# Second and fourth graph layer: natural column order, count blocks stationary in the second layer, seven buffers in the fourth

### What does this kernel compute?

```python
def layernorm_relu(x):
    return jnp.maximum(_layernorm(x), 0.0)

# second layer (edge_index = [src, dst]): row = src, col = dst
row, col = edge_index
deg = segment_sum(ones, row, n)
base = Xv @ W1.T + deg[:, None] * relu(w4)[None, :] @ W3.T
emb = 0
for _ in range(4):                       # the first turn gives relu(base)
    neigh = segment_sum(emb[col], row, n)
    emb = relu(base + neigh @ W2.T)

# fourth layer: self loops are added to row and col
norm = deg_inv_sqrt[row] * deg_inv_sqrt[col]
for _ in range(2):
    h = segment_sum(norm[:, None] * h[row], col, n)
out = relu(h @ W.T + b)
```

### What does the change do?

`A` is written with its columns in natural order: `item_columns` now splits a source into `hi = source // 392` and `lo = source % 392` (by arithmetic in floats; two more VectorE steps over 128 x 2432 elements). `AT` then has its rows in natural order as well, and the way of `E3` through DRAM before each hop goes.

The second layer reads `A` by groups of 7 node tiles of columns (896 columns, 1792 B of each row), with seven buffers of 7 row tiles each. A 128 x 128 block of `A` is stationary and the 192 columns of `E3` move. Seven node tiles of results share four PSUM banks, two to a bank, with a second set of four banks for the next group. The parts are summed, transposed, multiplied by `W2`, added to `base` and split for the next pass (into the other one of two `E3`) by group, between the matmuls of the next group. The first seven loads are issued beside the layer norm.

The fourth layer has seven buffers and seven PSUM banks, its first loads are issued beside the layer norm, and the loads of the second hop in the last turn of the first. What follows a hop is done by pieces of seven node tiles.

The diff; runs of removed lines that stand in full in the functions above are cut.

```diff
@@ -49,6 +49,9 @@
 ZR = (EP + NP) * D // (P * ZW * ZB)
 BN_EPS = 1e-5
 OUTSIDE = 1.0e6
+ROUND = 1.5 * 2.0 ** 23
+PT7 = 7
+PIECE = NT // PT7
 class Names:
@@ -1390,7 +1393,7 @@
         win = st.sb("win", [P, IT])
         dr = st.sb("dr", [P, IT, P + 2], I32)
         sr = st.sb("sr", [P, IT, P], I32)
-        hi = st.sb("hi", [P, IT, P], I32)
+        hi = st.sb("hi", [P, IT, P])
         rkr = st.sb("rkr", [P, IT, P])
         lor = st.sb("lor", [P, IT, P])
         cur, near = (st.sb(k, [P, IT * P]) for k in ("cur", "near"))
@@ -1458,9 +1461,13 @@
             def _(dve):
                 v = nc.vector
                 step = InOrder(dve, s_d, IT + 7)
-                step(v.tensor_scalar(hi[:, :, :], sr[:, :, :], HI - 1, None, ALU.bitwise_and))
-                step(v.tensor_scalar(sr[:, :, :], sr[:, :, :], 4, None, ALU.logical_shift_right))
                 step(v.tensor_copy(lor[:, :, :], sr[:, :, :]))
+                step(v.tensor_scalar(hi[:, :, :], lor[:, :, :], -(LO - 1) / 2.0, 1.0 / LO, ALU.add, ALU.mult))
+                step(v.tensor_scalar(hi[:, :, :], hi[:, :, :], ROUND, None, ALU.add))
+                step(v.tensor_scalar(hi[:, :, :], hi[:, :, :], -ROUND, None, ALU.add))
+                step(v.scalar_tensor_tensor(out=lor[:, :, :], in0=hi[:, :, :], scalar=-float(LO), in1=lor[:, :, :],
+                                            op0=ALU.mult, op1=ALU.add))
                 step(v.scalar_tensor_tensor(out=rkr[:, :, :], in0=dr[:, :, 2:P + 2], scalar=float(HI), in1=hi[:, :, :],
                                             op0=ALU.mult, op1=ALU.add))
                 step(v.scalar_tensor_tensor(out=rkr[:, :, :], in0=spread(win[:, :].unsqueeze(2), [P, IT, P]),
@@ -1491,7 +1498,7 @@
             @block.tensor
             def _(pe):
                 for k, a in enumerate((rkr, lor)):
-                    pe.wait_ge(s_d, IT + 7 + 6)
+                    pe.wait_ge(s_d, IT + 7 + 8)
                     for n, r in enumerate(range(0, IT, 4)):
                         if k * 5 + n >= 2:
                             pe.wait_ge(s_tc, k * 5 + n - 1)
@@ -1512,15 +1519,24 @@
 def layer1(nc, g):
-    PASSES = 3
-    R = 7
-    HB = 8
+    PASSES, GR = 3, NT // PIECE
+    CW = PIECE * P
     with Stage(nc, "l1") as st:
         base = st.sb("base", [P, NT, D])
+        a = [st.sb(f"a{c}", [P, PIECE, CW], BF16) for c in range(GR)]
+        s_in, s_used = ([st.sem(f"{k}{c}") for c in range(GR)] for k in ("in", "used"))
+        Acols = g.A[0:NP * HI, :].rearrange("(n h) l -> n (h l)", h=HI).rearrange("(t p) k -> p t k", p=P)
         with Stage(nc, "l1n") as sn:
             s_ln, s_act, s_h = sn.sem("ln"), sn.sem("act"), sn.sem("h")
             with sn.block() as block:
                 layernorm_relu(nc, g, sn, block, s_ln, s_act, s_h)
+                @block.sync
+                def _(sp):
+                    for c in range(GR):
+                        sp.dma_start(a[c][:, :, :], Acols[:, c * PIECE:(c + 1) * PIECE, 0:CW]).then_inc(s_in[c], 16)
         node_product(nc, g, "l1b", [g.h], g.d["L1_W1T"], base)
         with Stage(nc, "l1v") as sn:
             w4 = sn.sb("w4", [D, 1])
@@ -1556,108 +1572,124 @@
                     nc.tensor.matmul(pv[:, 0:D], spread(w4[:, :], [D, P]), w3[:, :], start=True, stop=True)\
                         .then_inc(s_m, 1)
...
+        E3 = [st.sb(f"E3{k}", [P, NT, 3 * D], BF16) for k in range(2)]
+        r, emb, sm = (st.sb(k, [P, PIECE, D]) for k in ("r", "emb", "sm"))
+        sT = st.sb("sT", [D, CW])
+        w2 = st.sb("w2", [D, D])
+        pn = [[st.ps(f"pn{k}_{b}", [P, 512]) for b in range(4)] for k in range(2)]
+        s_c, s_d, s_sm, s_t, s_tc, s_nm, s_add, s_go = (st.sem(k) for k in
+                                                        ("c", "d", "sm", "t", "tc", "nm", "add", "go"))
+        STEP = 6
+        MORE = STEP * GR
+        def known(n, under):
+            return isinstance(n, int) and n < under
+        def groups(eng, p, body):
+            body(p * GR, p % 2, True)
+            def turn(i):
+                for k in range(2):
+                    body(i * 2 + (p * GR + 1 + k), (p + 1 + k) % 2, False)
+            repeat(eng, (GR - 1) // 2, turn)
         with st.block() as block:
             @block.sync
             def _(sp):
-                sp.dma_start(w2[:, :], g.d["L1_W2T2"]).then_inc(s_c, 16)
+                sp.dma_start(w2[:, :], g.d["L1_W2T2"][0:D, :]).then_inc(s_c, 16)
+                def load(n, col):
+                    for c in range(GR):
+                        sp.wait_ge(s_used[c], n)
+                        sp.dma_start(a[c][:, :, :], Acols[:, c * PIECE:(c + 1) * PIECE, bass.ds(col, CW)])\
+                            .then_inc(s_in[c], 16)
+                for p in range(PASSES):
+                    if p:
+                        load(p * GR, 0)
+                    with sp.Fori(1, GR) as i:
+                        load(i + p * GR, i * CW)
                 sp.wait_ge(s_c, 16)
...
             @block.tensor
             def _(pe):
...
+                def transposes(n, k):
+                    pe.wait_ge(s_sm, n + 1)
+                    pe.sem_inc(s_go, 1)
+                    for q in range(PIECE):
+                        mm = nc.tensor.transpose(pn[k][q // 4][0:D, q % 4 * P:(q % 4 + 1) * P], sm[:, q, :],
+                                                 g.ident[:, :])
+                    mm.then_inc(s_t, 1)
+                def products(n, k):
+                    pe.wait_ge(s_tc, n + 1)
+                    for q in range(PIECE):
+                        mm = nc.tensor.matmul(pn[k][2][:, q * D:(q + 1) * D], sT[:, q * P:(q + 1) * P], w2[:, :],
+                                              start=True, stop=True)
+                    mm.then_inc(s_nm, 1)
                 pe.wait_ge(s_c, 16)
...
+                for p in range(PASSES):
+                    def body(n, k, first):
+                        if not known(n, 2):
+                            pe.wait_ge(s_add, n - 1)
+                        for c in range(GR):
+                            pe.wait_ge(s_in[c], n * 16 + 16)
+                            if first:
+                                pe.wait_ge(s_d, MORE * p + STEP * (c + 1))
+                            for t in range(PIECE):
+                                for q in range(PIECE):
+                                    mm = nc.tensor.matmul(pn[k][q // 2][:, q % 2 * 3 * D:(q % 2 + 1) * 3 * D],
+                                                          a[c][:, t, q * P:(q + 1) * P], E3[p % 2][:, c * PIECE + t, :],
+                                                          start=c + t == 0 and q % 2 == 0, stop=c + t == GR + PIECE - 2,
+                                                          skip_group_check=True)
+                            mm.then_inc(s_used[c], 1)
+                            if c == 0 and not known(n, 1):
+                                transposes(n - 1, 1 - k)
+                            if c == 2 and not known(n, 1):
+                                products(n - 1, 1 - k)
+                    groups(pe, p, body)
+                transposes(PASSES * GR - 1, (PASSES - 1) % 2)
+                products(PASSES * GR - 1, (PASSES - 1) % 2)
             @block.vector
             def _(dve):
-                step = InOrder(dve, s_e)
-                step(nc.vector.memset(E3[:, :, 3 * D:4 * D], 0.0))
-                step(nc.vector.tensor_scalar(emb[:, :, :], base[:, :, :], 0.0, None, ALU.max))
+                v = nc.vector
+                step = InOrder(dve, s_d)
+                for i in range(GR):
+                    step(v.tensor_scalar(emb[:, :, :], piece(base, i), 0.0, None, ALU.max))
+                    split_piece(v, step, emb[:, :, :], E3[0], i, r)
                 for p in range(PASSES):
...
+                    def body(n, k, first):
+                        i = n - p * GR
+                        dve.wait_ge(s_used[GR - 1], n + 1)
+                        for b in range(3):
+                            v.tensor_reduce(sm[:, 2 * b:2 * b + 2, :],
+                                            pn[k][b][:, 0:6 * D].rearrange("p (q k d) -> p q d k", q=2, k=3), AX_X, ALU.add)
+                        v.tensor_reduce(sm[:, 6, :], pn[k][3][:, 0:3 * D].rearrange("p (k d) -> p d k", k=3), AX_X,
+                                        ALU.add).then_inc(s_sm, 1)
+                        dve.wait_ge(s_t, n + 1)
+                        v.tensor_copy(sT[:, 0:4 * P], pn[k][0][0:D, 0:4 * P])
+                        v.tensor_copy(sT[:, 4 * P:CW], pn[k][1][0:D, 0:3 * P]).then_inc(s_tc, 1)
+                        dve.wait_ge(s_nm, n + 1)
+                        v.tensor_tensor(emb[:, :, :], pn[k][2][:, 0:PIECE * D].rearrange("p (t d) -> p t d", d=D),
+                                        piece(base, i), ALU.add).then_inc(s_add, 1)
+                        dve.wait_ge(s_add, n + 1)
+                        if p + 1 < PASSES:
+                            step = InOrder(dve, s_d, n * STEP + MORE)
```

(189 more changed lines are left out.)

### Where does the old version spend its time?

The page is one execution under the profiler, slowest core; times in us unless marked ns, Lnnn a source line. Parts: engine busy times, 40 slices in busy tenths (PEclk is TensorE's granted clock), DMA queues, the critical chain, the costliest instruction groups (busy, mean ns, idle before and its releaser), DMA issues. The chain is left out here.

```text
span 7605.2 us, 111259 instructions
## 1 busy us (share of the span) xinstructions
PE 5193.9 (68%) x32496; PEld 4104.9 (54%) x32496; DVE 3059.2 (40%) x3604; ACT 1808.3 (24%) x3868; POOL 3961.1 (52%) x3496
## 2 busy tenths in 40 slices
PE   0132888888888888606988967777777777515566
PEld 0131555555555555404555557777777777515566
DVE  2585777777777777533011021111111111130101
ACT  0001454554554545300000002222222222100000
POOL 0273888888888888640000027777777777630000
PEclk9955888888888888757988965555555555558888
DMA  7012555555555555404877936666666666507675
GB/s 291 19 37 73 139 151 148 146 153 144 149 156 143 153 145 147 109 19 157 287 232 232 295 108 196 206 192 208 193 206 195 204 198 202 143 14 240 208 255 184
DMA packets 585295, 1269.32 MB, mean 167 GB/s; under 512 B 188701, under 2 KB 354334, under 8 KB 559464
## 3 DMA queue, kind: packets, MB, share of 16 engines
q1 hardware_dynamic: 306856, 735.61, 30.4%
q10 hardware_dynamic: 166656, 412.78, 16.0%
q0 software_dynamic: 111424, 117.64, 8.1%
HBM read 931.07 MB, written 491.89 MB: 187 GB/s over the span
## 5 line engine op out<-in xcount | busy, mean ns | idle before, releaser
L559 POOL DMA_INDIRECT att_gl<-tab_l,att_ix x1568 | 1966.5, 1254 | 487.7 <-issue 463.4
L1032 POOL DMA_INDIRECT sum_gl<-tab_l,sum_ixs x1568 | 1558.7, 994 | 560.4 <-issue 495.9
L799 ACT ACTIVATE att_acc<-att_pc 128x392 bf16<-128x392 f32 x2352 | 1085.6, 496 | 1422.3 <-PE att_pc L578 1270.6
L575 PE MATMUL att_pc<-att_ohl,att_ohv 128*128 128x392 bf16 x2352 | 859.0, 365 | 291.3 <-DVE att_ohl L674 290.9
L986 PE MATMUL sum_pm<-sum_msg,sum_S 128*128 128x64 f32 x3136 | 678.4, 408 | 451.2 <-ACT sum_msg L1009 451.1
L578 PE MATMUL att_pc<-att_acc,att_ohv 128*128 128x392 bf16 x2352 | 850.4, 362 | 163.1 <-ACT att_acc L799 158.3
L986 PEld LDWEIGHTS sum_pm<-sum_msg,sum_S 128*128 128x128 f32 x3136 | 651.0, 317 | 485.6 <-issue 485.6
L1597 PE MATMUL l_pn<-l_a,l_E 128*128 128x392 bf16 x4704 | 792.7, 332 | 77.8 <-DVE l_E L1510 68.8
L956 DVE TENSOR_TENSOR sum_t<-sum_pb,sum_gl 128x512 f32<-128x512 f32 x196 | 135.5, 691 | 1658.4 <-DMA sum_gl<-tab_l,sum_ixs 1433.3
L968 PE MATMUL sum_pb<-sum_wbs,sum_ea 64*128 64x64 f32 x3136 | 694.5, 419 | 24.8 <-DMA sum_ea<-in_ea64T 24.8
L968 PEld LDWEIGHTS sum_pb<-sum_wbs,sum_ea 64*128 64x128 f32 x3136 | 676.1, 329 | 36.4 <-DMA sum_ea<-in_ea64T 25.0
(11 more groups left out here) (306 smaller groups left out, 5393.5 us busy)
## 6 DMA issues: line engine op xcount, KB each, us to landing
A<-att_acc SPq DMA_DIRECT2D x2352, 98.0 KB
l_a<-A SPq DMA_DIRECT2D x294, 784.0 KB, 4.3
l_at<-AT SPq DMA_DIRECT2D x98, 1568.0 KB
att_dall<-in_dst ACTq DMA_DIRECT2D x224, 448.0 KB
sum_dall<-in_dst SPq DMA_DIRECT2D x196, 512.0 KB, 4.8
sum_a<-A SPq DMA_DIRECT2D x49, 1568.0 KB
AT<-sum_at ACTq DMA_DIRECT2D x49, 1568.0 KB, 7.0
tot<-att_o ACTq DMA_DIRECT2D x56, 1022.0 KB
```

Of the source, the lines that this page charges most:

```text
L559: nc.gpsimd.indirect_dma_start(out=gl[s][:, c, :], out_offset=None, in_=g.tab_l, in_offset=bass.IndirectOffsetOnAxis(ap=ix[s][:, c:c + 1], ...
L575: nc.tensor.matmul(pc[c][m % 2][:, 0:LO], ohv[c][h][:, m, :, 0], ohl[c][h][:, m // 2, :, m % 2], start=True, stop=False)
L799: nc.scalar.activation(acc[c][m][:, :], pc[c][m % 2][:, 0:LO], ACT.Copy).then_inc(s_acc[c], 1)
L1032: nc.gpsimd.indirect_dma_start(out=gl[s][:, j, :], out_offset=None, in_=g.tab_l, in_offset=bass.IndirectOffsetOnAxis(ap=ixs[s][:, j:j + 1] ...
```

### How long did it take before?

| what | value |
| --- | --- |
| time, median of 3 runs | 7587.83 us (7575.97 to 7588.03) |
| the profiled execution | 7607.01 us |
| its span in the profile | 7605.2 us |
| TensorE matmuls busy | 5193.9 us, 68% of the span |
| weight loads (overlap the matmuls) | 4104.9 us, 54% |
| VectorE busy | 3059.2 us, 40% |
| ScalarE busy | 1808.3 us, 24% |
| GpSimd busy | 3961.1 us, 52% |
| second layer, first to last matmul over `A` | 3525.4 to 4412.4 us |
| same stretch, DMA | 230.66 MB, mean 260 GB/s |
| fourth layer, stretch 6840 to 7605 us, DMA | 168.72 MB, mean 221 GB/s |

### What did the forecast say?

Matmuls were to bind the fourth layer, and the second if its loads kept up. Sum: 7588 - 265 (fourth) - 215 (second) + 5 (source numbers) = about 7110 us, between 7035 and 7200, with chance 0.97 of faster.

### What happened to the run time?

The kernel now needs 7.3% less time.

The changed kernel takes 7032.78 us (median of 8 runs, 7022.06 to 7042.74), the kernel before 7585.24 us (median of 8, 7574.47 to 7604.17): a ratio of 0.9271, 95% interval 0.9259 to 0.9284, or 552 us less.

What follows compares the result with a forecast made beforehand.

Steps and rivals of the forecast that it cites:

- The fourth layer would save 265 us, bound by matmuls: Fourth layer: with seven buffers loads queue up, matmuls bind at 414 us plus some 10 us between hops, saving about 265 us.
- The second layer would save 215 us: Second layer: 215 us taken as likeliest, between 230 us saved if loads keep up and 160 at an estimated 300 GB/s.
- loads keep up: Second layer: if loads bring 236 MB at 340 GB/s, it takes 700 us in place of 930 and saves 230 us.
- What lay between the passes: Second layer: the waits between passes go, within the 230 us saved if the loads keep pace.
- The fewer columns: Second layer: the new form has 7203 matmuls of 192 columns, 620 us at 86 ns each.
- The steps on the source numbers would cost 5 us: Natural column order of `A`: the extra steps on the source numbers cost about 5 us.
- The way to the other side: Second layer 1200 us with 1792 B pieces under 200 GB/s, fourth layer's loads no faster: 7750 us; chance of slower 0.02.

Runs made afterwards that it cites:

- e3: Not a run: the text has only the buffer `E3`, whose 192 columns move in the second layer of the changed kernel; no measured time of its own.

### Why was the prediction right in direction and too small in size?

The forecast was 7110 us, between 7035 and 7200: 265 us less in the fourth layer, 215 less in the second, 5 more for the new order. The kernel became 552 us faster (7585.2 to 7032.8 us) because in both rebuilt layers TensorE now streams almost without waiting, and in the second it streams a quarter fewer columns. Two parts carry most of it. The second layer sends 7203 x 192 columns through TensorE in place of 4704 x 392: 603.6 us in place of 792.7, 189 us less. The fourth no longer waits for loads: with all of the change kept, but each load held back until the tile two places before it had been used, the kernel took 7204.4 us, 172 us more.

**The fourth layer would save 265 us, bound by matmuls.** Right in mechanism, 26 us short: the traces show 291 us. From first to last matmul it went from 650.8 to 423.6 us, 227 us, and the forecast had 651 and 424. That the 424 came out is partly luck: it was 414 us of matmuls and 10 us of waiting between the hops, and measured were 404.8 us of matmuls and 18.8 of waiting, six times 2.6 us for the next piece of the split at the start of the first hop and 3.0 us between the hops. Loads did keep up, as the 420 to 430 GB/s of an earlier burst had suggested; with every second matmul of the layer left out they ran at 422 GB/s, and the change asks for 397. What was mis-sized is the head. The forecast took off the 40 us of the way of `E3` through DRAM; the stretch from the layer norm to the first matmul shrank by 57 us (83.2 to 26.3), since the split into three parts goes by pieces too and the first matmul starts after one piece:

```profile
6547.89 0.62 DVE L1517 CAST l_E<-l_r 128x448 bf16<-128x448 f32 x1
6548.55 0.62 DVE L1894 TENSOR_TENSOR top_h<-top_h,l_dis 128x448 f32<-128x448 f32 x1
...
6548.66 1.28 PE L1881 MATMUL l_pn<-l_E,l_at 128*128 128x192 bf16 x7 [39.02 <-DVE l_E L1517]
```

Before, a product and five steps of the split, 3.4 us each over all nodes, stood there first. Another 7 us went from the tail behind the hops (62.8 to 55.6). Of the 227 us, 172 are the depth of the loads and the other 55 mostly what lay between the hops, where TensorE had sat idle for 69 us.

**The second layer would save 215 us.** This is the step that failed, in its size: it was 65 us short. The sum had two values, 230 us if the loads keep up and 160 if pieces of 1792 B move at an estimated 300 GB/s, and a value in between was taken. No run shows 300 GB/s as a limit, and the 160 has a slip: 236 MB at 300 GB/s are 787 us and not 770, so that 143 us would have been saved. There was no such limit: with the matmuls of three of each seven row tiles left out and all loads kept, pieces of that size came at 404 GB/s, and the layer needs 366. This doubt about the loads cost the forecast only 15 of the 65 us; the other 50 are terms that were mis-sized, as the next paragraph tells. By the traces the layer saved 280 us, and putting the old form of the layer back alone gave 7303.8 us, 271 us more than the change. The Trainium skill, page "DMA: Bandwidth & Descriptors", section "Bandwidth", lists 425 GB/s for a 16 MB load; this case's 12.5 KB rows at 422 to 427 GB/s agree. Its section "Where 436 GB/s comes from" takes about 358 GB/s as what binds loads from HBM, while the section "Bandwidth" gives that figure for two cores that stream at once. By 358 GB/s the second layer would be held at about 236 MB / 358 GB/s = 659 us, an estimate, and the measured 404 and 422 GB/s on one core decide against it here.

**Even the "loads keep up" value was 50 us short.** It set 930 us against 700. From the first split to the next layer's first step the layer took 940 us before (3504.8 to 4445.3) and 662 after (3493.3 to 4155.7). The old side was thus set 10 us too short; among what it left out are 9.2 us in which the products with `W2` waited for the copies out of the banks. Another 2 us lie between the layer norm and the first split. The 38 us on the new side have three sources:

- A matmul of 192 columns was sized at 86 ns, from a tile of 49 that covers 4.22 us alone. In an unbroken stream it is 82.5 ns in the fourth layer and 603.6 / 7203 = 83.8 ns here: one matmul takes 246 ns from start to end by the traces (median), though the next starts 82.5 ns after it, so that a tile that stands alone counts the end of its last matmul in full (4.22 us and not 4.04). This is 16 of the 38 us. The Trainium skill, page "TensorE: Matmul & The Clock Gate", section "Wait — 56ns, not 53.3ns?", gives N columns / 2.4 GHz plus about 2.5 ns for back-to-back matmuls; for 192 columns that is 82.5 ns, and the trace agrees.
- The 20 us kept for start and end were about 14: the first matmul starts 4 us after the first split step, and the end takes 10.5 us behind the last matmul, where before it was 32.9.
- Transposes and products were sized at 60 us. They are busy for 57.1, but beside the matmuls over `A` they add only 44.5 us to the stretch (648.1 - 603.6): part of their time overlaps, and those of the last group fall behind it.

What lay between the passes is gone, as forecast: 55 us of idle time inside the stretch before (887.0 - 832.2), none after (648.1 us, busy for 648.1). The granted clock of the stretch went from 0.94 to 1.00 (1.00 is the 2.4 GHz level); before it had fallen around the pauses between passes, to 0.65 from 3800 to 3860 us and 0.59 from 4100 to 4150, against 0.99 within a pass. Transposes and products of a group are now slipped into the matmuls of the next one:

```profile
3717.11 0.93 PE L1624 MATMUL l_pn<-top_ident,l_sm 128*64 128x128 f32 x7
3717.87 8.25 PE L1646 MATMUL l_pn<-l_E,l_a 128*128 128x192 bf16 x98
3726.05 1.77 PE L1631 MATMUL l_pn<-l_w,l_sT 64*128 64x64 f32 x14
3727.75 7.43 PE L1646 MATMUL l_pn<-l_E,l_a 128*128 128x192 bf16 x88
```

**The fewer columns are the second layer's main part.** The forecast had them in its count of matmuls, 7203 of 192 columns. With 64 columns of zeros put back beside the 192 the matmuls took 796.1 us and the kernel 7228.4 us, 196 us more. So 189 of the 239 us between first and last matmul are the columns (the stationary operand of before held a quarter of zeros, and the rows of `A` had to pass those as well), 55 the pauses, less 5 us for the transposes that are new there (44.5 us of transposes and products in the stretch, 39.5 of products before).

**The steps on the source numbers would cost 5 us.** Right: the chain of VectorE steps up to the first cast took 12.6 us before (661.11 to 673.66) and 16.7 after (652.92 to 669.66), 4 us more. Whether the kernel's time grew by as much is not shown, for the stretch in which they lie varies by 14 us between traces.

**The way to the other side, 1792 B pieces at under 200 GB/s and loads that don't gain from depth.** Neither happened; the pieces were measured at 404 GB/s, and the depth of the loads gained 172 us.

The sum was thus short by 26 us in the fourth layer and 65 in the second by the traces, 91 us, and by the medians of the whole kernel it is 77. The traces of the two kernels differ by 25 us more than the medians do, 22 of them because the profiled execution of before was that much over its median. So part of the 572 us that the traces give to the two layers may belong to that one execution, and which part stays open.

### What carries over to other kernels?

Where a stage may turn out bound by either of two things, take the ceiling of each from rows and let the later one set the time; a value in between them fits neither case. A busy share of the DMA engines of 1.00 is no ceiling, and a load queue that waits for buffers is no proof of room: it waited 508 us in the fourth layer before and 255 us with half of its matmuls left out, and in both TensorE waited for loads. Ask whether the compute engine waits for loads, and to find the ceiling leave some of its work out. Take a matmul's cost from an unbroken stream, not from a short tile between waits. And where an operand has to be padded to serve as the stationary one, count the columns that are streamed both ways: here 192 columns filled one and a half blocks of 128, two had to be paid for (4704 x 392 columns), and as the moving operand they cost just what they are (7203 x 192).

### What did the hardware show that was not expected?

- Loads from DRAM in pieces of 1792 B reached 404 GB/s on one core, only 4% under the 422 GB/s of pieces seven times as long.
- The share of DMA time was 1.00 at 366 GB/s, where TensorE waited for no load, and 1.05 at 404 GB/s and 1.00 at 422, where it did.
- With loads as the limit, SyncE took 3.7 us (median) to issue a load of 1.6 MB in pieces of 1792 B, and 0.33 us for one in pieces of 12.5 KB; with TensorE as the limit the former took 0.37 us.
- With each load held back until the tile two places before it had been used, a tile of 1.606 MB took about 6.1 us (4.04 us plus 172 us over 84 tiles); with seven buffers in turn 2.05 us of that were gone.
- The same copies out of PSUM took 842 ns on ScalarE and 802 ns on VectorE when they wrote every sixteenth element, and 502 and 557 ns when they wrote neighbours.
